# Attention outputs kept transposed, with their sums inverted apart, in a one-core decoder layer

**Profile.** One profiled execution on the slowest core, in us unless ns is written; L12 is line 12 of the kernel. 1 busy time (PEld: TensorE's weight loads), 2 busy tenths in 40 slices (PEclk: granted clock), 3 DMA queues, 4 the chain that ended last, 5 costly groups with the idle time before them and its releaser, 6 DMA issues. The chain is left out here.

```text
span 721.5 us, 15836 instructions
## 1 busy us (share of the span) xinstructions
PE 654.3 (91%) x5488; PEld 447.3 (62%) x5488; DVE 547.3 (76%) x1160; ACT 428.9 (59%) x849; POOL 331.3 (46%) x306
## 2 busy tenths in 40 slices
PE   5788899999999999999999999999999999977683
PEld 4354566676767576676767675767766666634341
DVE  2463886979798888989797988889888978674623
ACT  2326476757667485757577675857576757644140
POOL 3207481817373553728082735537282818362001
PEclk9698999999999999999999999999999999997675
DMA  4323233332413233242424132322423231303000
GB/s 138 97 66 99 78 91 90 89 90 52 135 51 94 74 91 86 75 119 75 119 56 137 46 104 68 91 81 80 115 75 105 75 104 31 104 2 103 16 1 29
DMA packets 64511, 58.31 MB, mean 81 GB/s; under 512 B 9136, under 2 KB 64176, under 8 KB 64432
## 3 DMA queue, kind: packets, MB, share of 16 engines
q1 hardware_dynamic: 64432, 57.31, 28.2%
HBM read 14.81 MB, written 4.19 MB: 26 GB/s over the span
## 5 line engine op out<-in xcount | busy, mean ns | idle before, releaser
L854 DVE TENSOR_REDUCE peakX<-work 128x2 f32<-128x512 f32 x256 | 158.7, 681 | 6.3 <-PE work L446 5.0
L719 ACT ACTIVATE ptX<-score 128x512 f32<-128x512 f32 x256 | 135.7, 608 | 33.7 <-PE score L488 32.7
L842 DVE TENSOR_REDUCE peakS<-work 128x2 f32<-128x512 f32 (+3 forms) x176 | 105.6, 635 | 25.7 <-PE work L432 25.6
L711 ACT ACTIVATE ptS<-score 128x512 f32<-128x512 f32 x192 | 105.0, 619 | 7.0 <-PE score L471 6.9
L1077 POOL TENSOR_SCALAR_AFFINE_SELECT ptS<-ptS 128x512 f32<-128x512 f32 (+1 forms) x96 | 87.1, 920 | 35.3 <-ACT ptS L711 34.1
L446 PE MATMUL work<-kaX,qaX 96*128 96x256 bf16 x512 | 89.5, 278 | 9.1 <-DVE peakX L854 4.2
L488 PE MATMUL score<-qaX,kaX 98*128 98x256 bf16 x512 | 86.0, 283 | 7.4 <-DMA qaX<-negX 6.5
L1099 POOL COPY vaX<-kvraw 128x256 f32<-128x256 f32 x32 | 12.9, 431 | 172.8 <-PE out_bank L528 172.8
L1091 POOL TENSOR_TENSOR q_rsq<-q_msq,halfpow 128x32 f32<-128x32 f32 x16 | 87.0, 5436 | 2.6 <-POOL q_msq L1086 0.4
L1091 POOL TENSOR_TENSOR k_rsq<-k_msq,halfpow 128x32 f32<-128x32 f32 x16 | 86.9, 5433 | 2.3
L446 PEld LDWEIGHTS work<-kaX,qaX 96*128 96x128 bf16 x512 | 43.7, 99 | 56.9 <-DVE peakX L854 21.1
(11 more groups left out here) (115 smaller groups left out, 1218.6 us busy)
## 6 DMA issues: line engine op xcount, KB each, us to landing
qaS<-partS SPq DMA_DIRECT2D x96, 128.0 KB, 2.4
kaX<-k_parts SPq DMA_DIRECT2D x96, 128.0 KB, 2.4
qaX<-q_parts SPq DMA_DIRECT2D x96, 128.0 KB, 2.4
xT<-in_xT SPq DMA_DIRECT2D x16, 256.0 KB, 3.1
ctxT<-in_ctxT SPq DMA_DIRECT2D x16, 256.0 KB, 3.1
x_res<-in_x SPq DMA_DIRECT2D x16, 256.0 KB, 3.1
out<-x SPq DMA_DIRECT2D x16, 256.0 KB, 2.2
wkvx<-in_wkv SPq DMA_DIRECT2D x1, 512.0 KB, 5.6
```

What stands on the lines that cost most here:

```text
L711: act.activation(dst, score_of(b, "S", c)[:, :], ACT.Exp, scale=SCALE)\
L719: act.activation(ptX[:, kt, h:h + 2, :].rearrange("p h q -> p (h q)"), score_of(b, "X", c)[:, :], ACT.Exp, scale=SCALE).then_inc(signal["e ...
L842: dve.tensor_reduce(peak["S"][:, 0:HC * BLOCKS].rearrange("p (x i) -> p i x", i=BLOCKS)[:, i, x:x + n], w[:, 0:n * keys].rearrange("p (j k ...
L854: dve.tensor_reduce(top[:, t, h:h + 2], w[:, :].rearrange("p (h k) -> p h k", h=2), AX.X, ALU.max).then_inc(w.drained, 1)
```

**Timings so far.**

| What | Value |
|---|---|
| time, median of 3 runs | 725.98 us (724.38 to 727.94) |
| profiled execution: its time, its span | 723.18 us, 721.5 us |
| TensorE matmul busy | 654.3 us (91% of the span) |
| VectorE busy | 547.3 us (76%) |
| ScalarE busy | 428.9 us (59%) |
| GpSimd busy | 331.3 us (46%) |
| granted TensorE clock, mean | 0.954 |
| row maxima on VectorE, X and S | 158.7 and 105.6 us |
| the three subtractions of low parts on VectorE | 11.0, 11.1 and 10.9 us |
| multiplications by the inverted sums on VectorE, S and X | 13.6 and 13.6 us |
| first and last step that adds the bias of the third layer (16 of them) | start at 154.5 and 714.0 us |

**Reference program.**

```python
x = _layernorm(x + _L0_attn_ref(x, w_attn, w_proj))            # causal, one k and v for all heads
x = _layernorm(x + _L0_xattn_ref(x, ctx, Wq, Wkv, Wproj, q_gamma, k_gamma))
x = _layernorm(x + _L0_ffn_ref(x, weights, scale, bias))       # signs of weights, scale, bias, clip
...
    att = jax.nn.softmax(att, axis=-1)
    y = jnp.einsum('bhqk,bkd->bhqd', att, v)
    y = y.transpose(0, 2, 1, 3).reshape(Bv, Tv, D)
    return y @ w_proj
...
    q = _rmsnorm(q, q_gamma)
    k = _rmsnorm(k, k_gamma)
    attn = jax.nn.softmax(jnp.einsum('bhld,bhmd->bhlm', q, k) * scale, axis=-1)
    out = jnp.einsum('bhlm,bhmd->bhld', attn, v)
    return out.transpose(0, 2, 1, 3).reshape(B, L, D) @ Wproj
```

**Modification.** The results of `pvS` and `pvX` are never transposed to tokens. Each is evicted into two tiles, one for each half of the heads. Four steps of DMA follow: `den` collects the rows of sums into a small tile of 128 by 32; `shift` moves the 16 output rows per head of the second tile into the free rows of the first; after one reciprocal on VectorE (`rden`), `rstore` writes the inverses to memory and `rload` reads them back with each row repeated over 16 partitions. One multiplication on VectorE (`on`) then writes the operand of the projection, whose weight rows are reordered on the host. `t1`, `t2` and the two evictions behind `t2` are gone. The subtractions that give the low parts (`qLow`, `kXLow`, `qXLow`) move from VectorE to GpSimd. All five lists are new: the filling and draining are written out as lists of their own, and the steady turn runs 7 times (6 on GpSimd).

```diff
-        ot = {n: sb("ot" + n, [P, 4, T]) for n in "SX"}
-        rden = {n: sb("rden" + n, [P, TT, H]) for n in "SX"}
-        on = {n: sb("on" + n, [P, TT, D]) for n in "SX"}
+        ot = {n: [sb(f"ot{n}{half}", [P, DC * T]) for half in range(2)] for n in "SX"}
+        den = {n: sb("den" + n, [P, 32]) for n in "SX"}
+        rden = {n: sb("rden" + n, [P, 32]) for n in "SX"}
+        rall = {n: sb("rall" + n, [P, DC * T]) for n in "SX"}
...
+            def take_sums(tag):
+                def emit(b, half):
+                    if b >= 1:
+                        sp.wait_ge(signal["rden" + tag], done(b - 1, "rden" + tag))
+                    sp.wait_ge(signal["ot" + tag], done(b, "ot" + tag, half + 1))
+                    sp.dma_start(den[tag][64 * half:64 * (half + 1), :], ot[tag][half][HD:P:32, :])\
+                        .then_inc(signal[f"den{tag}{half}"], 16)
+            def shift(tag):
+                def emit(b, k):
+                    sp.wait_ge(signal[f"den{tag}0"], done(b, f"den{tag}0"))
+                    sp.wait_ge(signal["ot" + tag], done(b, "ot" + tag))
+                    for j in range(4):
+                        sp.dma_start(ot[tag][0][32 * j + HD:32 * (j + 1), :], ot[tag][1][32 * j:32 * j + HD, :])\
+                            .then_inc(signal["shift" + tag], 16)
+            def store_sums(tag):
+                def emit(b, k):
+                    if b >= 1:
+                        sp.wait_ge(signal["rload" + tag], done(b - 1, "rload" + tag))
+                    sp.wait_ge(signal["rden" + tag], done(b, "rden" + tag))
+                    for half in range(2):
+                        sp.dma_start(sums[tag].rearrange("(j g) n -> g j n", g=2)[half, :, :],
+                                     rden[tag][64 * half:64 * (half + 1), :]).then_inc(signal["rstore" + tag], 16)
+            def load_sums(tag):
+                def emit(b, k):
+                    sp.wait_ge(signal["rstore" + tag], done(b, "rstore" + tag))
+                    if b >= 1:
+                        sp.wait_ge(signal["on" + tag], done(b - 1, "on" + tag))
+                    sp.dma_start(rall[tag][:, :], sums[tag].unsqueeze(1).to_broadcast([8, HD, DC * T]))\
+                        .then_inc(signal["rload" + tag], 16)
...
-            def t1(tag):
-                def step(b, t):
-                    pe.wait_ge(signal["ot" + tag], done(b, "ot" + tag))
-                    w = Use("t1" + tag, t, b)
...
-                    for g in range(4):
-                        mm = pe.transpose(w[:, g * P:(g + 1) * P], ot[tag][:, g, t * P:(t + 1) * P], ident[:, :])
-            def t2(tag):
-                def step(b, k):
...
-                    transpose_tokens("t2" + tag, b, on[tag])
             def t3(tag, weights, loaded, n_loaded):
                 def step(b, k):
...
-                    source = Use("t2" + tag, 0, b)
-                    pe.wait_ge(source.drained, source.n + 1)
+                    pe.wait_ge(signal["on" + tag], done(b, "on" + tag))
...
-                    act.activation(ot[tag][:, 2 * half:2 * half + 2, :].rearrange("p g t -> p (g t)"), out_of(b, tag, half)[:, :],
-                                   ACT.Copy).then_inc(signal["ot" + tag], 1)
+                        for name in (f"den{tag}1", "shift" + tag) if half else ("on" + tag,):
+                            act.wait_ge(signal[name], done(b - 1, name))
+                    act.activation(ot[tag][half][:, :], out_of(b, tag, half)[:, :], ACT.Copy)\
+                        .then_inc(signal["ot" + tag], 1)
...
-                        "t2S": copy_out("t2S", onT["S"], "t3S"), "t2X": copy_out("t2X", onT["X"], "t3X"),
...
+            def invert(tag):
+                def emit(b, k):
...
+                    dve.reciprocal(rden[tag][:, :], den[tag][:, :]).then_inc(signal["rden" + tag], 1)
             def normalise(tag):
-                def emit(b, t):
...
-                    dve.tensor_tensor(on[tag][:, t, :].rearrange("p (h d) -> p h d", d=HD), o[:, :, 0:HD],
-                                      rden[tag][:, t, :].unsqueeze(2).to_broadcast([P, H, HD]), ALU.mult)\
-                        .then_inc(w.drained, 1)
+                def emit(b, k):
+                    dve.wait_ge(signal["rload" + tag], done(b, "rload" + tag))
+                    dve.wait_ge(signal["shift" + tag], done(b, "shift" + tag))
...
+                    dve.tensor_tensor(onT[tag][:, :, :].rearrange("p c t -> p (c t)"), ot[tag][0][:, :],
+                                      rall[tag][:, :], ALU.mult).then_inc(signal["on" + tag], 1)
...
-            def low(n):
-                    dve.tensor_tensor(partX[n][b % 2][:, 2, :, :], restX[n][:, :, :], partX[n][b % 2][:, 1, :, :], ALU.subtract)\
+            def low(n):
+                    pool.tensor_tensor(partX[n][b % 2][:, 2, :, :], restX[n][:, :, :], partX[n][b % 2][:, 1, :, :], ALU.subtract)\
...
+            def qLow(b, k):
+                pool.tensor_tensor(partS[b % 2][:, 2, :, :], restS[:, :, :], partS[b % 2][:, 1, :, :], ALU.subtract)\
```

The steady turn of the sync engine's list after the change, where `step:k/batch` is counted from the turn's own batch (of the five lists, the one that the new transfers are in):

```diff
+qXstack:2/4 shiftX/3 mS/6 rstoreX/3 rloadX/3 loadR/6 loadC/6 qSstack:0/7 qSstack:1/7 qSstack:2/7 denS:0/6 denS:1/6
+mX/4 rstoreS/6 shiftS/6 rloadS/6 store/2 loadX/9 denX:0/4 kXstack:0/5 kXstack:1/5 qXstack:0/5 kXstack:2/5 qXstack:1/5
+denX:1/4
```

More of the change, by code:

```diff
@@ L46 @@
 ORDER = {
[L47 to L74, removed]
+    "SP": ("""
+loadX/1 qSstack:0/0 qSstack:1/0 qSstack:2/0 weights:0/0 weights:1/0 loadX/2 loadR/0 mS/0 qSstack:0/1 qSstack:1/1
+qSstack:2/1 denS:0/0 denS:1/0 rstoreS/0 shiftS/0 loadX/3 rloadS/0 loadC/1 mS/1 loadR/1 qSstack:0/2 qSstack:1/2
@@ new lines @@
+shiftX/1 mS/4 rstoreX/1 rloadX/1 loadR/4 loadC/4 qSstack:0/5 qSstack:1/5 qSstack:2/5 denS:0/4 denS:1/4 mX/2 rstoreS/4
+shiftS/4 rloadS/4 store/0 loadX/7 denX:0/2 kXstack:0/3 kXstack:1/3 qXstack:0/3 kXstack:2/3 qXstack:1/3 denX:1/2
+qXstack:2/3 shiftX/2 mS/5 rstoreX/2 rloadX/2 loadR/5 loadC/5 qSstack:0/6 qSstack:1/6 qSstack:2/6 denS:0/5 denS:1/5
+mX/3 rstoreS/5 shiftS/5 rloadS/5 store/1 loadX/8 denX:0/3 kXstack:0/4 kXstack:1/4 qXstack:0/4 kXstack:2/4 denX:1/3
+qXstack:1/4
+""", 7, """
+qXstack:2/4 shiftX/3 mS/6 rstoreX/3 rloadX/3 loadR/6 loadC/6 qSstack:0/7 qSstack:1/7 qSstack:2/7 denS:0/6 denS:1/6
@@ new lines @@
+mX/4 rstoreS/6 shiftS/6 rloadS/6 store/2 loadX/9 denX:0/4 kXstack:0/5 kXstack:1/5 qXstack:0/5 kXstack:2/5 qXstack:1/5
+denX:1/4
+""", """
+qXstack:2/11 shiftX/10 mS/13 rstoreX/10 rloadX/10 loadR/13 loadC/13 qSstack:0/14 qSstack:1/14 qSstack:2/14 denS:0/13
+denS:1/13 mX/11 rstoreS/13 shiftS/13 rloadS/13 store/9 denX:0/11 kXstack:0/12 kXstack:1/12 qXstack:0/12 kXstack:2/12
+qXstack:1/12 denX:1/11 qXstack:2/12 shiftX/11 mS/14 rstoreX/11 rloadX/11 loadR/14 loadC/14 qSstack:0/15 qSstack:1/15
+qSstack:2/15 denS:0/14 denS:1/14 mX/12 rstoreS/14 shiftS/14 rloadS/14 store/10 denX:0/12 kXstack:0/13 kXstack:1/13
@@ new lines @@
+qXstack:0/13 kXstack:2/13 qXstack:1/13 denX:1/12 qXstack:2/13 shiftX/12 mS/15 rstoreX/12 rloadX/12 loadR/15 loadC/15
+denS:0/15 denS:1/15 mX/13 rstoreS/15 shiftS/15 rloadS/15 store/11 kXstack:0/14 kXstack:1/14 kXstack:2/14 qXstack:0/14
+denX:0/13 qXstack:1/14 qXstack:2/14 denX:1/13 shiftX/13 rstoreX/13 rloadX/13 mX/14 store/12 kXstack:0/15 kXstack:1/15
+qXstack:0/15 kXstack:2/15 denX:0/14 qXstack:1/15 qXstack:2/15 denX:1/14 shiftX/14 rstoreX/14 rloadX/14 mX/15 store/13
+denX:0/15 denX:1/15 shiftX/15 rstoreX/15 rloadX/15 store/14 store/15
@@ new lines @@
+"""),
+    "PE": ("""
+kvS/0 qS/0 vT/0 qS/1 kvS/1 maxS:0/0 maxS:1/0 maxS:2/0 maxS:3/0 maxS:4/0 maxS:5/0 maxS:6/0 maxS:7/0 maxS:8/0 maxS:9/0
+maxS:10/0 mS/0 qS/2 qkS:0/0 qkS:1/0 qkS:2/0 qkS:3/0 qkS:4/0 qkS:5/0 qkS:6/0 qkS:7/0 qkS:8/0 qkS:9/0 vT/1 qkS:10/0
+qkS:11/0 pvS:0/0 kvS/2 pvS:1/0 maxS:0/1 maxS:1/1 maxS:2/1 maxS:3/1 maxS:4/1 maxS:5/1 maxS:6/1 maxS:7/1 maxS:8/1
+maxS:9/1 maxS:10/1 kv:0/0 kv:1/0 mS/1 qS/3 t3S/0 vT/2 qkS:0/1 qkS:1/1 qkS:2/1 qkS:3/1 qkS:4/1 qkS:5/1 qkS:6/1 qkS:7/1
+qkS:8/1 x1T/0 qkS:9/1 kvS/3 qkS:10/1 qkS:11/1 pvS:0/1 q/0 pvS:1/1 maxS:0/2 maxS:1/2 maxS:2/2 maxS:3/2 maxS:4/2
@@ new lines @@
+maxS:9/6 qkX:8/3 maxS:10/6 qkX:9/3 x2T/2 qkX:10/3 qkX:11/3 qkX:12/3 pvX:0/3 mS/6 kX/4 qkX:13/3 qkX:14/3 qkX:15/3 ffn/2
+qX/4 pvX:1/3 qS/8 t3S/5 kv:0/5 kv:1/5 maxX:0/4 maxX:1/4 maxX:2/4 maxX:3/4 qkS:0/6 qkS:1/6 maxX:4/4 qkS:2/6 maxX:5/4
+qkS:3/6 maxX:6/4 qkS:4/6 maxX:7/4 qkS:5/6 maxX:8/4 qkS:6/6 qkS:7/6 maxX:9/4 qkS:8/6 maxX:10/4 qkS:9/6 maxX:11/4
+qkS:10/6 maxX:12/4 qkS:11/6 pvS:0/6
+""", 7, """
+maxX:13/4 maxX:14/4 t3X/3 maxX:15/4 vT/7 pvS:1/6 mX/4 x1T/5 kvS/8 q/5 maxS:0/7 maxS:1/7 maxS:2/7 maxS:3/7 maxS:4/7
@@ new lines @@
+qkX:0/4 qkX:1/4 maxS:5/7 qkX:2/4 maxS:6/7 qkX:3/4 qkX:4/4 qkX:5/4 maxS:7/7 qkX:6/4 maxS:8/7 qkX:7/4 maxS:9/7 qkX:8/4
+maxS:10/7 qkX:9/4 x2T/3 qkX:10/4 qkX:11/4 qkX:12/4 pvX:0/4 mS/7 kX/5 qkX:13/4 qkX:14/4 qkX:15/4 ffn/3 qX/5 pvX:1/4
+qS/9 t3S/6 kv:0/6 kv:1/6 maxX:0/5 maxX:1/5 maxX:2/5 qkS:0/7 qkS:1/7 maxX:3/5 maxX:4/5 qkS:2/7 maxX:5/5 qkS:3/7 qkS:4/7
```

(113 more changed lines are left out.)

152 lines of the change are left out of this document (125 added, 27 removed).

**Outcome.** Slower: a run takes 4.4% more time than it did.

The kernel after takes 756.71 us (median, 754.16 to 764.09) against 725.18 us: a ratio of 1.0443, with a 95% interval of 1.0407 to 1.0479. It is slower by 4.4%, where 685 us were forecast.

The account below looks back on a forecast made before the run. The prediction took TensorE to bound the kernel where the change acts. It summed 726 - 56 (transposes) + 6 (drain) + 9 (waits for VectorE's maxima) = 685 us, range 671 to 704.

Parts of the forecast that it names:

- TensorE bounds the kernel, and what leaves it leaves the time nearly in full.: Mid-run, TensorE is busy 233.6 of 240 us; removing 384 transposes frees 56.2 us, expected off the time nearly in full.
- 18 transfers are 10 us more of the sync engine per batch, which has room; inside the pipeline their latency lies beside other work.: Sync engine, each batch: 18 added transfers at about 0.56 us of issue, 10 us, fit its room; pipeline hides their latency.
- The way to the other side: In-order sync engine: a sum/inverse wait delays q/k stacking, costing TensorE 4.5 us a batch; about 742 us; slower 0.06.
- the sum's own 6 and 9 us: Additions to the forecast time: 6 us for the last batches' transfers in the drain, 9 us for waits on VectorE's maxima.
- Three transfers in a row replace two short transposing steps: 6 us in the drain.: Drain, last batches: three successive transfers of 1.8 to 2.4 us each replace two short transposing steps, adding 6 us.
- VectorE's maxima will show as waits: 9 us: VectorE, about 31 us a batch against TensorE's 35 to 36: some waits for its maxima show, cutting gain 9 us.
- GpSimd still has spare time.: GpSimd, busy 126.3 of 240 us mid-run, takes VectorE's three low-part subtractions, some 33 us in all, and keeps room.

**Why the prediction was wrong.**

**What made it slower.** The main cause is the new transfers in the sync engine's in-order list. With everything else of the change in place and the 18 transfers per batch left out, the kernel took 718.9 us; with them issued and nobody computing with their results, 745.9 us; with the results waited for, 756.7 us. So 38 us are the transfers', and 27 of them come with their issue, before anybody computes with what they bring. Against the kernel before (725.2 us) the account in medians is: -31 us for the transposes taken out, +13 for the reciprocal and multiplication on VectorE with the subtractions on GpSimd, +12 for the new lists, +27 for issuing the transfers, +11 for waiting on them. The sum is +32 us, what was measured; each step is uncertain by some 3 to 5 us, and the parts were put on in this one sequence only.

**"TensorE bounds the kernel, and what leaves it leaves the time nearly in full."** That held in direction. With the transposes out and nothing in their place TensorE was still busy 236.11 of 240 us in the middle. The size was wrong: 56.2 us, read from busy time, against 31 us measured. Busy times of small groups of matmuls overlap their successors (eight transposes had 1.04 us of busy time, and the next matmuls started 0.88 us after them); by distances of starts the transposes came to 43 us, and why 31 was left of these stays open. With this alone put right the forecast would still have been faster.

**"18 transfers are 10 us more of the sync engine per batch, which has room; inside the pipeline their latency lies beside other work."** This is the step that failed. The engine has room over a whole turn, but not where it counts. Keys, queries and row maxima are issued in one burst between two fixed points, the last scores of one batch and the first of the next, and the burst grew from 9.0 to 12.8 us in the turns compared (without and with transfers). Whatever stands last in it comes late. In the kernel after that is the rows of maxima: 22.0 us of TensorE's waiting in 14 waits, 4.2 us before. With the maxima issued ahead of the four transfers that move half of the outputs these waits fell to 1.0 us, and the kernel gained only 7 us (749.7): the inverted sums came no earlier, VectorE waited 20.5 us for them instead of 7.8, and TensorE 19.6 us instead of 3.9 for the reductions of maxima that VectorE does behind. That it is the issue is read from the burst, in which the sync engine pauses for at most 0.4 us in all, and from the landings: key and query transfers take a median of 2.4 us from issue to landing before and after. The loads of the next inputs did become slower (context 3.1 to 3.9 us), but no wait of TensorE is put down to them. The transfers were not tried on another engine's list.

The Trainium skill, in DMA: Bandwidth & Descriptors, section Issuing engines are not separate DMA queues, says that starting DMAs from several engines saves only the initiating time, "which is usually small relative to the DMA itself". Here the measurement differs in weight: an issue took about 0.58 us beside a landing of 2.4, and 19 in a row made 12.8 us of the path.

**The way to the other side** was the in-order sync engine too, priced at 742 us and given 6 in 100, but by another mechanism: a wait on a sum or an inverse that holds back the stacking of queries and keys. The stacking was not held back by one (it starts within 0.5 us after the last scores), and in the burst the engine hardly waits; it is the plain issue of the added transfers, and the rows of maxima behind them come late. So that the sign came out this way is not a hit of this rival. Its 742 us leave out the sum's own 6 and 9 us; with them it gives 757 us, and that this is the measured time would be luck, since its 56 us were 31. The order of the list was in the diff: the four transfers that move half of the outputs (`shiftX`) stand directly in front of the maxima (`mS`). The trace of before showed how little there was to spare:

```profile
395.63 1.18 SPq L341 DMA_DIRECT2D qaS<-negS  x2
...
400.40 0.38 PE L471 MATMUL score<-qaS,kaS 98*128 98x512 bf16 x1
```

In this turn the two transfers of the maxima were issued, last in the burst, until 396.81 us, one lands 1.9 us after its issue (median), and the first matmul that needs them started at 400.40 us. That leaves about 2 us, and 3.8 us of issue were put in front.

**"Three transfers in a row replace two short transposing steps: 6 us in the drain."** The mechanism was right, the size too small: 11 us for the whole run (745.9 to 756.7), nearly all of it at the end, where TensorE waits 10.76 us for the last batch instead of 1.89 us when it need not wait for the trip. The 1.8 to 2.4 us for each transfer were the row's smallest value and its median; its largest was 3.9. The four transfers that move half of the outputs are issued between collecting the sums and storing the inverses, until 726.02 us, and the reciprocal was done at 725.11, so that some 0.9 us of them are in the wait.

**"VectorE's maxima will show as waits: 9 us"; "GpSimd still has spare time."** The waits that showed were others. Moving the new work alone into the old lists cost 13 us, which no term held. In the traces TensorE is then idle 5 us longer, and busy 8 us longer with the same matmuls, at a mean granted clock of 0.940 instead of 0.950; how the 13 us divide between VectorE and GpSimd stays open. In the new lists the subtractions on GpSimd are not what costs: with them back on VectorE the kernel took 764.0 us. The new lists had no term either. Their 12 us are matched in size by 10.4 us of TensorE's waiting for the multiplication of the self-attention; that this wait is their cause is read from the trace and was not isolated.

**The granted clock** adds to the cost of a wait. After 2.16 us of idling the same pair of matmuls took 0.63 us instead of 0.38, at the lower of the two levels; the granted clock from 411.5 to 424.8 us is 0.87, and it was 1.00 in the same part of the turn ahead (372.3 to 383.4). That turn took 41.6 us (starts of the feed-forward layer at 399.05 and 440.64), the turn ahead of it 39.3. Over the run the same 5104 matmuls kept TensorE busy for 645.2 us at a mean granted clock of 0.925, and for 628.5 us at 0.950 in the kernel before without its transposes. So at most some 17 us of the 62 us between these two profiled runs are slower matmuls; the rest is idling.

**What to carry to other kernels.**

Work that is moved from a full engine into DMAs is paid in issue slots of one in-order list: lay out that list over a turn, look for the burst that lies between two fixed points, and count every new entry in front of its last one at full length. If moving the late entry forward only changes who waits, as it did here, suspect the length of the burst and not the order in it (one swap was tried here). Price a removal by the distance of starts in the timeline rather than by the busy time of its groups, and expect no more than that (here 56 us by busy time, 43 by starts, 31 measured).

**What the runs showed of the hardware.**

What an issue costs does not go by what it moves: a collection of sums (8 KB) took 0.59 us, a stack of keys (128 KB) 0.55 us, the repeated read-back (256 KB) 0.66 us, a load of the context (256 KB) 0.41 us.

VectorE is slowed by GpSimd's subtractions beside it. The multiplication of the self-attention (columns: ns min/median/max) in the kernel after:

```profile
L1071 DVE TENSOR_TENSOR onTS<-otS,rallS x16: 675/1557/1561, 50.8 to 644.2; 128x512 f32<-128x512 f32 x16
```

and with the subtractions back on VectorE:

```profile
L1077 DVE TENSOR_TENSOR onTS<-otS,rallS x16: 674/684/694, 52.4 to 647.7; 128x512 f32<-128x512 f32 x16
```

In one turn of the kernel after, a subtraction on GpSimd ran from 404.55 to 405.70 us, and the multiplication beside it from 404.69 to 406.25. The Trainium skill, in SBUF — State Buffer, section Who interferes with whom, says that an instruction of VectorE with two inputs in SBUF contends with one of GpSimd that reads SBUF, and that the contention is an exclusive lock; the trace agrees, with a multiplication that ends 0.55 us after the subtraction and takes 1557 instead of 684 ns (medians). The clip of the feed-forward layer, which has one input, goes from 426 to 937 ns (means) in the same comparison.
